# A four-layer decoder on one core: the swapped halves of rotated keys and queries by DMA in place of second projections, a row key mask, and one bias by TensorE

## The chip, the cores and the metric

The kernel runs on one core of one Trainium2 chip. The metric is the device time of one execution in microseconds. The kernel before took 4182.84 us, the median of three runs (4170.82 to 4194.0).

## The reference

The program computes a decoder of four layers on 128 sequences of 64 tokens, 128 features each, 8192 tokens in all, in float32. Every layer has a self-attention or a recurrent block, a cross-attention or a second attention, and a feed-forward part or a mixture of experts; each result is added to the tokens and normalised (post-norm). The change touches the attentions with 16 heads of 8 features. With the projections q, k and v of a sequence they all compute

```
rot(x)  = x * cos + swap(x) * sin        (where the attention rotates)
S       = rot(q) rot(k)^T / sqrt(8) + mask
out     = softmax(S) v Wo + bias
x       = layernorm(x + out)
```

`swap` exchanges features: neighbours 2i and 2i+1 in layer 0 and in layer 3, and the two halves of the 128 features in layer 2. The sign of the sine is in its table. Layer 0's self-attention rotates and is causal; its cross-attention has normalised heads, rotates, and is not masked. Layer 1's cross-attention masks keys by a row of 64 flags per sequence; layer 2's self-attention rotates and is causal, with biases; layer 3's cross-attention rotates normalised tokens and contexts, is masked by keys as well, and normalises the output of its heads.

## The kernel before, in words

All tokens stay in the tensor `X`, 64 tiles of 128 tokens by 128 features. One function, `attention`, builds each of the stages with 16 heads of 8: L0a (layer 0, self), L0x (layer 0, cross), L1x and behind it L1f in one block (layer 1, two attentions), L2a and behind it L2x in one block (layer 2), and L3x (layer 3). A pair is two tiles, four sequences; a stage has 32 pairs.

The five engines run the same loop over slots, a software pipeline (`all_pairs`). A slot T holds, on each engine, work of several pairs in an order written out by hand: the preparation of pair T+3 (GpSimd), the projections of pair T+2, the scores of pair T, the turned probabilities and the product with the values of pair T-1, and the output projection and normalisation of pairs T-2 and T-3. Each engine executes its own list in order; `made` is a wait on another engine's count of pairs, `parity_wait` a wait on transfers, and `pace` a semaphore increment.

Per pair, TensorE writes the scores (L550) into four banks, behind the mask: sixteen small causal matmuls (L544) in L0a and L2a, or four of 128 rows and 512 columns with the key mask (L539) in L1x and L3x. VectorE takes the row maximum (L762) and subtracts it (L765), ScalarE takes the exponential (L737), TensorE turns the probabilities (L599), ScalarE copies them (L677), TensorE multiplies by the values (L663), and VectorE divides by the sums (L829). TensorE turns that (L612) and projects it (L652). VectorE adds the residual (L797), which GpSimd has summed with the bias before (`XR`, L474), and normalises the rows (L786).

The rotation: for keys, and then for queries, `fill_projection` makes two projections of 256 columns into one bank, with the weight (L579) and with the weight whose columns are swapped (L581). ScalarE copies both into `RK` (`raw_parts`, L682 without bias, L683 and L684 with it). `rope_product` (L396) multiplies both by the cosine and sine tables: the keys' on VectorE in L0a and L3x, in VectorE's slot T for pair T+2 right behind the subtraction, and on GpSimd in L2a; the queries' always on GpSimd. GpSimd adds the two parts (keys L514, queries L519), at the end of its slot, for pair T+2. SP then issues four transfers of keys (L382) which spread the heads over a block form `KB`, 32 partitions of 1 KB each, and the slot's one or two loads of the context (L359, L370, L375; L365 in L0x). In L3x the context's tile and the tokens' tile are turned and copied one after the other (L561, L697, L566, L700), with a stop of TensorE between them.

Of the kernel before, what the change touches and what calls it, by code (L numbers as in the profile page):

```python
# [10 lines left out]
P = 128  # L11
# [165 lines left out]
def build(nc, io, out):  # L177
    ctx = ExitStack()
    with ctx:
# [74 lines left out]
        def attention(L, q, k, v, o, qs=None, ks=None, bq=None, bqs=None, bk=None, bks=None, bo=None,  # L254
# [5 lines left out]
            turned = ks is not None  # L260
# [3 lines left out]
            rows_on_dve = True  # L264
            XS = mem.sb("XS", [P, 2, 2, D])
            CS, CN = (mem.sb(n, [P, 2, 2, D]) for n in ("CS", "CN")) if turn_c or tally or by_rows else (None, None)
            XR = mem.sb("XR", [P, 2, 2, D])
            XT = mem.sb("XT", [P, 2, 2 * P])
            CT = mem.sb("CT", [P, 2, 2 * P]) if turn_c else None
            CR, CV = (mem.sb(n, [P, 2, 2 * P]) for n in ("CR", "CV")) if raw else (None, None)  # L270
            RA = mem.sb("RA", [P, 2, 2, 2 * P]) if by_rows else None
            RK = mem.sb("RK", [P, 2, 512]) if turned else None
# [41 lines left out]
            bias_row = rowx[:, 0, :] if ln_o else bo  # L314
# [30 lines left out]
            def sync(sp):  # L345
                def slot(T):
# [29 lines left out]
                    if K.ok:  # L376

                        made(sp, "k_roped" if turned else "o_k", K.p + 1)
                        pace(sp, S)
                        made(sp, "scores", K.p - 1)  # L380
                        for b in range(HQ):
                            sp.dma_start(KB[b:P:HQ, K.u, b, :, :].rearrange("p s k -> p (s k)"), KT[b:P:HQ, K.u, :]).then_inc(parity_sem("keys_in", K), 16)  # L382
# [10 lines left out]
            def rope_product(eng, n, tab):  # L393

                parts = RK[:, n].rearrange("p (c s k) -> p c s k", c=2, s=4)
                return eng.tensor_tensor(parts, parts, rope[:, tab:tab + 2, :].unsqueeze(2).to_broadcast([P, 2, 4, SEQ]), ALU.mult)  # L396

            def gpsimd(g):
# [38 lines left out]
                def slot(T):  # L437
# [9 lines left out]
                    if F.ok:  # L447
# [6 lines left out]
                        if not rows_on_dve:  # L454
# [4 lines left out]
                            nc.gpsimd.tensor_tensor(rows_of(F), RB[:, F.u], rs[:, F.u, 1, :].unsqueeze(2).to_broadcast([P, 2, D]), ALU.mult).then_inc(S["out_rows"].sem, 1)  # L459
                    A = T - 2  # L460
# [16 lines left out]
                    if N.ok and not by_rows:  # L477
                        if turn_c:
                            parity_wait(g, "rows_in", N, 16)
                            made(g, "f_tc", N.p - 1)  # L480
# [10 lines left out]
                        if keep is not None:  # L491
                            nc.gpsimd.tensor_tensor(keep[0][:, bass.ds(N.t, 2), :], rows_of(N), keep[1].unsqueeze(1).to_broadcast([P, 2, D]), ALU.add)
                    U = T - 4
# [12 lines left out]
                    M = T + 2  # L506
                    if turned and M.ok:

                        if not products_on_dve:
                            made(g, "o_k", M.p + 1)  # L510
                            rope_product(nc.gpsimd, 0, ck).then_inc(S["gates"].sem, 1)
                        made(g, "gates", M.p + 1)
                        parity_wait(g, "keys_in", M - 2, 16 * HQ)
                        nc.gpsimd.tensor_tensor(KT[:, M.u], RK[:, 0, 0:256], RK[:, 0, 256:512], ALU.add).then_inc(S["k_roped"].sem, 1)  # L514
                        made(g, "o_q", M.p + 1)
                        rope_product(nc.gpsimd, 1, cq).then_inc(S["gates_out"].sem, 1)
                        made(g, "gates_out", M.p + 1)
                        made(g, "scores", M.p - 1)
                        nc.gpsimd.tensor_tensor(QT[:, M.u], RK[:, 1, 0:256], RK[:, 1, 256:512], ALU.add).then_inc(S["q_roped"].sem, 1)  # L519
# [8 lines left out]
            def tensor(pe):  # L528
                def scores(T):

                    made(pe, "q_roped" if turned else "o_k" if by_rows else "o_q", T.p + 1)
                    parity_wait(pe, "keys_in", T, 16 * HQ)
                    made(pe, "shifted", T.p)
                    quarter = lambda r: slice(32 * r, 32 * r + 32)
                    pace(pe, S)
                    if mask is per_tile:
                        mk = mask(T).unsqueeze(2).to_broadcast([P, 2, HQ, SEQ])
                        for r in range(4):
                            nc.tensor.matmul(psS[:, r].rearrange("p (j b) k -> p j b k", j=2), idb[:, :], mk, start=True, stop=False, skip_group_check=True)  # L539
                    if mask is static:  # L540
# [2241 lines left out]
```

## Time and profile before

| | us |
|---|---|
| median of three runs | 4182.84 |
| the profiled execution | 4155.67 |
| its span, first to last instruction | 4153.9 |
| TensorE busy in it | 3530.4 (85%) |
| VectorE busy | 2990.6 (72%) |
| ScalarE busy | 2297.5 (55%) |
| GpSimd busy | 1906.2 (46%) |

The mean granted clock of TensorE is 0.924 of its full 2.4 GHz. The stages with the rotating attentions lie at the start (L0a, up to about 310 us), in the middle (L2a, from about 2530 us) and near the end (L3x, about 3640 to 4010 us). A row of a view in order of time gives start and duration in us, engine, line, operation, output and inputs, count, and in brackets the engine's idle time before it with what released it. PEld is TensorE's loading of weights, beside its matmuls; SPq is SP's own queue, where a row is the issue of a transfer and not the transfer. Shares of busy time are averages over stages with different limits; what one stage's time per pair is, is read from the starts of its row maxima.

### The profile page before, as it was taken

How to read it: one execution, taken by the hardware profiler on the slowest of the kernel's cores; microseconds unless marked ns; L12 is line 12 of the kernel's file. 1: busy time of each engine (PE TensorE's matmuls, PEld its weight loads, DVE VectorE, ACT ScalarE, POOL GpSimd, SP SyncE). 2: the span in 40 equal slices, each digit the busy share in tenths (PEclk: the TensorE clock that was granted, in tenths of full speed). 3: DMA queues.
4: the chain of work that ended last, by engine and by line, in shares of the span. 5: the costliest groups of instructions: out<-in, count | busy, mean ns of one | idle time of the engine just before them, and what ended most of it. 6: DMA issues, size and time to landing. Idle time of an engine off the chain costs nothing. (4 is left out here: it accounts for less than half of the span.)

```text
span 4153.9 us, 127331 instructions
## 1 busy us (share of the span) xinstructions
PE 3530.4 (85%) x46648; PEld 2650.8 (64%) x46648; DVE 2990.6 (72%) x6186; ACT 2297.5 (55%) x3952; POOL 1906.2 (46%) x3001
## 2 busy tenths in 40 slices
PE   8996884788799998999996856999989688879986
PEld 6885763455577775777885635778864344556764
DVE  6886974245699886778883276888877588658875
ACT  5775751334344444767771345777754366456653
POOL 6878956534342111223544434662222355357754
PEclk9997986899899999999995987999989799989998
DMA  2011213677100000110003840001112000000001
GB/s 81 29 55 55 70 48 104 175 197 196 46 17 5 1 0 19 45 45 27 17 15 95 231 131 13 14 14 53 50 42 63 28 1 0 1 26 25 23 10 41
DMA packets 311397, 219.01 MB, mean 53 GB/s; under 512 B 52176, under 2 KB 289744, under 8 KB 310992
## 3 DMA queue, kind: packets, MB, share of 16 engines
q1 hardware_dynamic: 251312, 166.50, 13.8%
q0 software_dynamic: 12288, 25.19, 2.1%
q10 hardware_dynamic: 47520, 23.60, 1.9%
q8 instruction: 177, 2.90, 0.3%
q14 instruction: 100, 0.82, 0.1%
HBM read 131.27 MB, written 54.53 MB: 45 GB/s over the span
## 5 line engine op out<-in xcount | busy, mean ns | idle before, releaser
L762 DVE TENSOR_REDUCE L1x_mx<-L1x_psS 128x32 f32<-128x2048 f32 x64 | 146.7, 2292 | 99.0 <-PE L1x_psS L550 99.0
L1510 DVE TENSOR_TENSOR L0f_G<-L0f_SG,L0f_psH 128x512 f32<-128x512 f32 x106 | 73.0, 689 | 200.1 <-remote 85.9
L762 DVE TENSOR_REDUCE L2a_mx<-L2a_psS 128x32 f32<-128x2048 f32 x64 | 146.7, 2292 | 77.5 <-PE L2a_psS L550 77.5
L2454 POOL TENSOR_TENSOR L1a_rs<-L1a_ag,eps 128x1 f32<-128x1 f32 x64 | 13.0, 203 | 403.5 <-DVE L1a_ag L2619 403.5
L451 POOL TENSOR_TENSOR L1x_rs<-L1x_mv,eps 128x2 f32<-128x2 f32 x64 | 12.5, 195 | 332.9 <-DVE L1x_mv L817 332.9
L1091 POOL DMA_INDIRECT L0f_sorted_x<-X,L0f_IDX x128 | 123.1, 962 | 87.7 <-issue 34.1
L765 DVE TENSOR_TENSOR L2a_PR<-L2a_psS,L2a_mx 128x2048 f32<-128x2048 f32 x64 | 146.7, 2292 | 7.3
L765 DVE TENSOR_TENSOR L1x_PR<-L1x_psS,L1x_mx 128x2048 f32<-128x2048 f32 x64 | 146.7, 2292 | 7.3
L677 ACT ACTIVATE L2a_PT<-L2a_psP 128x512 f32<-128x512 f32 x256 | 146.1, 598 | 2.9 <-PE L2a_psP L599 1.2
L677 ACT ACTIVATE L1x_PT<-L1x_psP 128x512 f32<-128x512 f32 x256 | 145.9, 595 | 2.6 <-PE L1x_psP L599 0.8
L599 PE MATMUL L1x_psP<-W,L1x_PR 128*128 128x128 f32 x1024 | 146.5, 276 | 0.2
L599 PE MATMUL L2a_psP<-W,L2a_PR 128*128 128x128 f32 x1024 | 145.7, 275 | 0.2
L737 ACT ACTIVATE L1x_PR<-L1x_PR 128x2048 f32<-128x2048 f32 x64 | 122.3, 1911 | 36.2 <-DVE L1x_PR L765 36.2
L2543 PE MATMUL L1a_psO<-rest_WO,L1a_OT 128*64 128x128 f32 x2048 | 125.9, 276 | 13.4 <-ACT L1a_OT L2568 6.4
L737 ACT ACTIVATE L2a_PR<-L2a_PR 128x2048 f32<-128x2048 f32 x64 | 122.6, 1915 | 18.6 <-DVE L2a_PR L765 18.5
L2543 PEld LDWEIGHTS L1a_psO<-rest_WO,L1a_OT 128*64 128x64 f32 x2048 | 110.8, 137 | 33.1 <-ACT L1a_OT L2568 33.1
L2477 PE MATMUL L1a_psF<-L1a_XT,rest_WQ 128*128 128x256 f32 x512 | 130.1, 388 | 2.0 <-DVE L1a_KT L2429 2.0
L663 PE MATMUL L2a_psB<-VB,L2a_PT 128*64 128x18 f32 x4096 | 131.1, 212 | 0.0
L663 PE MATMUL L1x_psB<-VB,L1x_PT 128*64 128x18 f32 x4096 | 131.1, 212 | 0.0
L599 PEld LDWEIGHTS L2a_psP<-W,L2a_PR 128*128 128x128 f32 x1024 | 119.5, 142 | 18.0 <-ACT L2a_PT L677 8.0
L599 PEld LDWEIGHTS L1x_psP<-W,L1x_PR 128*128 128x128 f32 x1024 | 117.2, 142 | 21.1 <-ACT L1x_PT L677 13.9
L663 PEld LDWEIGHTS L2a_psB<-VB,L2a_PT 128*64 128x64 f32 x4096 | 124.7, 138 | 7.9 <-issue 0.4
(627 smaller groups left out, 11671.1 us busy)
## 6 DMA issues: line engine op xcount, KB each, us to landing
L0f_WB<-in_w12a SPq DMA_DIRECT2D x53, 312.0 KB
L0f_XB<-L0f_sorted_x SPq DMA_DIRECT2D x53, 256.0 KB
L0f_sorted_y<-L0f_YB ACTq DMA_DIRECT2D x53, 256.0 KB
L1m_WB<-in_w12b SPq DMA_DIRECT2D x37, 321.0 KB
L1m_XB<-L1m_sorted_x SPq DMA_DIRECT2D x37, 256.0 KB
L1m_sorted_y<-L1m_YB ACTq DMA_DIRECT2D x37, 256.0 KB
L0x_VS<-in_ctx SPq DMA_DIRECT2D x64, 128.0 KB, 2.8
KB<-L1x_QK SPq DMA_DIRECT2D x256, 32.0 KB, 1.8
```

Source lines behind the costliest of these rows:

```text
L451: nc.gpsimd.tensor_tensor(rs[:, F.u, 0, :], mv[:, F.u, :, 1], eps[:, 0:2], ALU.add).then_inc(S["var_eps"].sem, 1)
L599: m = nc.tensor.transpose(psP[:, bank, n, :], PR[:, A.u, r, b:b + 2, :].rearrange("p h k -> p (h k)"), ident)
L663: m = nc.tensor.matmul(psB[64 * s:64 * s + 64, (j * HP + b) * VW:(j * HP + b + 1) * VW], PT[:, j, b, 64 * s:64 * s + 64], VB[:, A.u, 2 * j ...
L677: nc.scalar.activation(PT[:, j, 4 * hb:4 * hb + 4, :], psP[:, bank], ACT.Copy).then_inc(S["pt_a"].sem, 1)
L737: nc.scalar.activation(PR[:, T.u], PR[:, T.u], ACT.Exp, scale=scale).then_inc(S["probs"].sem, 1)
L762: nc.vector.tensor_reduce(mx[:, T.u, :], sc, AX, ALU.max).then_inc(S["maxed"].sem, 1)
L765: nc.vector.tensor_tensor(PR[:, T.u].rearrange("p r h k -> p (r h) k"), sc, mx[:, T.u, :].unsqueeze(2).to_broadcast([P, 2 * HEADS, SEQ]), ...
L1091: nc.gpsimd.indirect_dma_start(out=sorted_x[p][:, :], out_offset=bass.IndirectOffsetOnAxis(ap=IDX[:, k, t:t + 1], axis=0), in_=X[:, t, :], ...
L1510: nc.vector.tensor_tensor(G[0:f, J % 2, c, :], SG[0:f, c, :], up, ALU.mult).then_inc(S["g_ready"].sem, 1)
L2454: nc.gpsimd.tensor_tensor(rs[:, A.par, 0:1], ag[:, A.par, 1:2], eps[:, 0:1], ALU.add).then_inc(S["var_eps"].sem, 1)
L2477: m = nc.tensor.matmul(bank[:, 256 * j:256 * j + 256], WQ[:, 2 * k + j, :], XT[:, N.u, :], start=True, stop=True)
L2543: m = nc.tensor.matmul(psJ[64 * s:64 * s + 64, :], OT[:, s, c, :], WO[:, s, c, :], start=c == 0, stop=c == QC - 1, skip_group_check=True)
```

## The change

Second projections go. For keys and queries one projection is made and copied, raw, to `RK[..., 0, ...]`. SP copies it to `RK[..., 1, ...]` with partitions exchanged: two transfers of 64 partitions for `halves` (L2a), eight of 16 partitions with stride 8 for `pairs` (L0a, L3x), each with 2 KB a partition, keys and queries together. `RK` is double-buffered. The key product on VectorE moves to the end of its slot T, behind the division, and waits for the copies of pair T+2. GpSimd's products and sums move from the end of its slot to a place early in it, and one slot later (pair T+1 in slot T). The key transfers of SP in these stages are those of pair T+1, and the copies of pair T+2 are issued behind them.

In L1x the key mask is no longer a 128-row tile: four small transfers per pair bring the mask rows of two sequences to partitions 32r and 32r+1 of `MQ`, and eight matmuls of 32 rows add them. In L3x, which keeps its mask form, the context's and the tokens' tiles are turned into one bank and copied by one instruction of 512 columns. In L0x the bias of the output is added by one TensorE matmul of 256 columns ahead of the output projection, and GpSimd's addition is gone. The diff, cut to its core:

```diff
+            RK = mem.sb("RK", [P, 2, 2, 2, 2 * P]) if turned else None
+            SWAPS = 0 if not turned else 2 if swap == "halves" else 8
...
+            bias_on_pe = by_rows
+            bias_row = rowx[:, 0, :] if ln_o else None if bias_on_pe else bo
...
+                    B = T + 1 if turned else K
+                    if B.ok:
+                        made(sp, "k_roped" if turned else "o_k", B.p + 1)
                         pace(sp, S)
+                        made(sp, "scores", B.p - 1)
                         for b in range(HQ):
+                            sp.dma_start(KB[b:P:HQ, B.u, b, :, :]..., KT[b:P:HQ, B.u, :]).then_inc(parity_sem("keys_in", B), 16)
+                    if turned and K.ok:
+                        made(sp, "o_k", K.p + 1)
+                        pace(sp, S)
+                        made(sp, "o_q", K.p + 1)
+                        for n in range(SWAPS):
+                            dst, src_ = (slice(64 * n, 64 * n + 64), slice(64 - 64 * n, 128 - 64 * n)) if swap == "halves" else (slice(n, P, 8), slice((n + 4) % 8, P, 8))
+                            sp.dma_start(RK[dst, K.u, 1, :, :], RK[src_, K.u, 0, :, :]).then_inc(parity_sem("stored", K), 16)
+                    if mask is by_key and K.ok:
+                        made(sp, "side_made", 1)
+                        pace(sp, S)
+                        for r in range(4):
+                            sp.dma_start(MQ[32 * r:32 * r + 2, K.u], maskk[0:P:SEQ, bass.ds(K.t, 2), :]).then_inc(parity_sem("w_in", K), 16)
...
+                    M = T + 1
+                    if turned and M.ok:
+                        if not products_on_dve:
+                            parity_wait(g, "stored", M, 16 * SWAPS)
+                            rope_product(nc.gpsimd, M, 0, ck).then_inc(S["gates"].sem, 1)
+                        made(g, "gates", M.p + 1)
+                        parity_wait(g, "keys_in", M - 2, 16 * HQ)
+                        nc.gpsimd.tensor_tensor(KT[:, M.u], RK[:, M.u, 0, 0], RK[:, M.u, 1, 0], ALU.add).then_inc(S["k_roped"].sem, 1)
+                        parity_wait(g, "stored", M, 16 * SWAPS)
+                        rope_product(nc.gpsimd, M, 1, cq).then_inc(S["gates_out"].sem, 1)
+                        made(g, "gates_out", M.p + 1)
+                        made(g, "scores", M.p - 1)
+                        nc.gpsimd.tensor_tensor(QT[:, M.u], RK[:, M.u, 0, 1], RK[:, M.u, 1, 1], ALU.add).then_inc(S["q_roped"].sem, 1)
...
+                    if mask is by_key:
+                        mk = MQ[:, T.u].unsqueeze(2).to_broadcast([P, 2, HQ, SEQ])
+                        for s in range(2):
+                            for r in range(4):
+                                nc.tensor.matmul(psS[64 * s:64 * s + 64, r]..., idb[quarter(r), 32 * r + s:32 * r + s + 1].to_broadcast([32, SEQ]), mk[quarter(r)],
+                                                 start=True, stop=False, skip_group_check=True)
...
-                def fill_projection(N, s_, w, ws, done):
-                    m = nc.tensor.matmul(psF[:, 0:256], w, s_[:, N.u, :], start=True, stop=True)
-                    if ws is not None:
-                        m = nc.tensor.matmul(psF[:, 256:512], ws, s_[:, N.u, :], start=True, stop=True)
-                    m.then_inc(S[done].sem, 1)
+                def fill_projection(N, s_, w, done):
+                    nc.tensor.matmul(psF[:, 0:256], w, s_[:, N.u, :], start=True, stop=True).then_inc(S[done].sem, 1)
...
+                        if bias_on_pe:
+                            nc.tensor.matmul(psJ, ident, bo.unsqueeze(1).to_broadcast([P, 2, D]), start=True, stop=False, skip_group_check=True)
...
+                            nc.scalar.activation(CX[:, N.u].rearrange("p c t -> p (c t)"), psF[:, :], ACT.Copy).then_inc(S["o_tx"].sem, 1)
...
-                    M = T + 2
-                    if turned and products_on_dve and M.ok:
-                        made(dv, "o_k", M.p + 1)
-                        rope_product(nc.vector, 0, ck).then_inc(S["gates"].sem, 1)
...
                         nc.vector.tensor_tensor(ON[:, A.u]..., ALU.mult).then_inc(S["normed"].sem, 1)
+                    M = T + 2
+                    if turned and products_on_dve and M.ok:
+                        parity_wait(dv, "stored", M, 16 * SWAPS)
+                        rope_product(nc.vector, M, 0, ck).then_inc(S["gates"].sem, 1)
...
-        run(attention("L0a", Wm("L0q"), Wm("L0k"), Wm("L0v"), Wm("L0o"), qs=Wm("L0qs"), ks=Wm("L0ks"), mask=static, tally=True, arrive=True))
+        run(attention("L0a", Wm("L0q"), Wm("L0k"), Wm("L0v"), Wm("L0o"), swap="pairs", mask=static, tally=True, arrive=True))
```

## Rows read from the trace of the kernel before

**Rows 1.** Busy us (instructions): PE, PEld, DVE, ACT, POOL; then clock, DMA, GB/s.
```profile
80.00:280.00 200.00, 195.88 (x3545) 163.51 (x3529) 178.19 (x309) 141.50 (x245) 171.34 (x354) 1.00 0.09 29
390.00:570.00 180.00, 156.91 (x2944) 131.77 (x2937) 175.55 (x266) 139.00 (x219) 178.04 (x315) 1.00 0.23 70
...
3700.00:3980.00 280.00, 257.37 (x3862) 196.96 (x3870) 247.86 (x455) 189.79 (x361) 194.88 (x301) 1.00 0.08 24
```

**Rows 2.** Row maxima: ns min/median/max, first to last start; L0a, L0x, L3x.
```profile
L762 DVE TENSOR_REDUCE L0a_mx<-L0a_psS x32: 2291/2292/2292, 29.4 to 304.3; 128x32 f32<-128x2048 f32 x32
...
L762 DVE TENSOR_REDUCE L0x_mx<-L0x_psS x32: 2280/2291/2293, 349.7 to 582.7; 128x32 f32<-128x2048 f32 x32
...
L762 DVE TENSOR_REDUCE L3x_mx<-L3x_psS x32: 2291/2292/2293, 3666.8 to 3999.8; 128x32 f32<-128x2048 f32 x32
```

**Rows 3.** In order of time, TensorE, one pair of L0a.
```profile
151.10 0.64 PE L544 MATMUL L0a_psS<-causal,pick 32*64 32x512 bf16 x16
151.53 1.07 PE L550 MATMUL L0a_psS<-KB,L0a_QK 32*64 32x256 f32 x32
...
154.34 0.59 PE L581 MATMUL L0a_psF<-L0a_XT,W 128*128 128x256 f32 x2
154.77 1.04 PE L599 MATMUL L0a_psP<-W,L0a_PR 128*128 128x128 f32 x8
```

**Rows 4.** In order of time, the masked half of L1x.
```profile
1697.79 2.29 DVE L762 TENSOR_REDUCE L1x_mx<-L1x_psS 128x32 f32<-128x2048 f32 x1 [1.79 <-PE L1x_psS L550]
...
1702.43 0.59 DVE L786 TENSOR_SCALAR X<-L1x_RB,L1x_mv,L1x_rs 128x128 f32 x2
...
1704.41 1.04 PE L539 MATMUL L1x_psS<-maskk,idb 128*128 x4
...
1705.38 1.12 PE L550 MATMUL L1x_psS<-KB,L1x_QK 32*64 32x256 f32 x32
...
1706.61 2.29 DVE L762 TENSOR_REDUCE L1x_mx<-L1x_psS 128x32 f32<-128x2048 f32 x1 [1.68 <-PE L1x_psS L550]
```

**Rows 5.** SP's queue in L0a; a row x2 runs on to the next issue.
```profile
204.94 0.46 SPq L382 DMA_DIRECT2D KB<-L0a_QK  x1
...
205.45 1.22 SPq L382 DMA_DIRECT2D KB<-L0a_QK  x2
...
206.08 1.23 SPq L382 DMA_DIRECT2D KB<-L0a_QK  x2
```

**Rows 6.** Transfers by line: KB each, median us from issue to landing.
```profile
L0x_VS<-in_ctx SPq DMA_DIRECT2D x64, 128.0 KB, 2.8
...
KB<-L1x_QK SPq DMA_DIRECT2D x256, 32.0 KB, 1.8
```

**Rows 7.** In order of time, L3x: products, the key sum, the first key transfer.
```profile
3799.99 0.68 DVE L396 TENSOR_TENSOR L3x_RK<-L3x_RK,rope 128x512 f32<-128x512 f32 x1
...
3800.86 0.72 POOL L514 TENSOR_TENSOR L3x_QK<-L3x_RK 128x256 f32<-128x256 f32 x1 [1.77 <-DVE L3x_RK L396]
...
3801.64 1.28 POOL L396 TENSOR_TENSOR L3x_RK<-L3x_RK,rope 128x512 f32<-128x512 f32 x1
3801.74 0.47 SPq L382 DMA_DIRECT2D KB<-L3x_QK  x1
```

**Rows 8.** In order of time, VectorE, one pair of L2a.
```profile
2699.45 2.29 DVE L762 TENSOR_REDUCE L2a_mx<-L2a_psS 128x32 f32<-128x2048 f32 x1 [1.03 <-PE L2a_psS L550]
...
2704.10 2.10 DVE L786 TENSOR_SCALAR X<-L2a_RB,L2a_mv,L2a_rs 128x128 f32 x2
...
2708.72 2.29 DVE L762 TENSOR_REDUCE L2a_mx<-L2a_psS 128x32 f32<-128x2048 f32 x1 [0.87 <-PE L2a_psS L550]
```

**Rows 9.** In order of time, TensorE and VectorE, one pair of L0x.
```profile
450.19 0.43 PE L612 MATMUL L0x_psP<-W,L0x_ON 128*128 128x128 f32 x2 [0.64 <-DVE L0x_ON L829]
...
456.09 1.12 PE L550 MATMUL L0x_psS<-KB,L0x_QK 32*64 32x256 f32 x32
...
457.42 2.29 DVE L762 TENSOR_REDUCE L0x_mx<-L0x_psS 128x32 f32<-128x2048 f32 x1
```

More of the change, by code:

```diff
@@ L259, in attention @@
             by_rows = tables is not None
-            turned = ks is not None
+            turned = swap is not None
             turn_c = cross and norm is not None and not by_rows
@@ L264, in attention @@
             rows_on_dve = True
+            MQ = mem.sb("MQ", [P, 2, 2, SEQ], BF16) if mask is by_key else None
             XS = mem.sb("XS", [P, 2, 2, D])
@@ L492, in slot @@
                             nc.gpsimd.tensor_tensor(keep[0][:, bass.ds(N.t, 2), :], rows_of(N), keep[1].unsqueeze(1).to_broadcast([P, 2, D]), ALU.add)
+                    if mask is by_key and T.i is None and T.c == -4:
+                        nc.gpsimd.memset(MQ[:, :, :, :], 0.0).then_inc(S["side_made"].sem, 1)
                     U = T - 4
@@ L712, in slot @@
                         elif turned:
[L713 to L714 removed]
+                            made(act, "k_roped", N.p - 1)
+                            pace(act, S)
+                            nc.scalar.activation(RK[:, N.u, 0, 0], psF[:, 0:256], ACT.Identity, bias=bk if bk is not None else zero).then_inc(S["o_k"].sem, 1)
                         else:
@@ L725, in slot @@
                         if turned:
-                            made(act, "q_roped", N.p)
-                            raw_parts(1, (bq, bqs)).then_inc(S["o_q"].sem, 1)
+                            made(act, "q_roped", N.p - 1)
+                            pace(act, S)
+                            nc.scalar.activation(RK[:, N.u, 0, 1], psF[:, 0:256], ACT.Identity, bias=bq if bq is not None else zero).then_inc(S["o_q"].sem, 1)
                         else:
@@ L2658, in build @@
         row_roots()
-        run(attention("L3x", wp[:, 0, :], wp[:, 2, :], wp[:, 4, :], wp[:, 5, :], qs=wp[:, 1, :], ks=wp[:, 3, :], bq=colx[:, 0:1], bqs=colx[:, 1:2],
-                  bk=colx[:, 2:3], bks=colx[:, 3:4], cq=4, ck=0, cross=True, norm="ln", mask=per_tile, ln_o=True))
+        run(attention("L3x", wp[:, 0, :], wp[:, 2, :], wp[:, 4, :], wp[:, 5, :], swap="pairs", bq=colx[:, 0:1],
+                  bk=colx[:, 2:3], cq=4, ck=0, cross=True, norm="ln", mask=per_tile, ln_o=True))
         channel_mix()
```

79 lines of the change are left out of this document (29 added, 50 removed).

## The prediction

> **What bounds the kernel now.** I read first the busy time by stretch, for three of the five attentions [rows 1], then the first and last start of the row maximum, the first vector instruction of every pair, which gives the time per pair [rows 2], then a pair or two of each stage in order of time, with the transfers' issue and landing [rows 3 to 9].
>
> The rows show a different limit in each stage. In L0a TensorE is busy 195.88 of 200 us and VectorE 178.19; 31 steps from 29.4 to 304.3 make 8.87 us a pair on average [rows 1, 2]. In L2a it is TensorE too: the starts are 9.27 us apart and VectorE idles 0.87 to 1.03 of them for the scores [rows 8]. The masked half of L1x takes 8.82 a pair, and VectorE idles 1.79 of them for TensorE's scores [rows 4]. L3x takes 333/31 = 10.74, with VectorE at 247.86 and TensorE at 257.37 of 280 [rows 1, 2]. L0x is VectorE's: 175.55 of 180 [rows 1]. The granted clock is 1.00 in the three stretches, so this is 2.4 GHz throughout and no term below depends on it.
>
> **The new ring.** The removed matmuls leave TensorE shorter. What is added is a chain that closes on itself once per pair, and its length is the main term. In L0a and L3x the key product for pair T+2 stands at the end of VectorE's slot T and waits for all eight copies of that pair. GpSimd then adds the two halves of the keys, in slot T+1. SP waits for that sum before it issues the four key transfers. Only behind these, on the same in-order queue, come the eight copies of pair T+3, for which VectorE's next product waits. Nothing overlaps in this ring, since each step waits for the one before it, and SP's queue cannot issue the copies early.
>
> Its length from rows: from the end of the product (3799.99 + 0.68 = 3800.67) to the key sum at 3800.86 is 0.19; the sum lasts 0.72 and SP starts 0.16 later, at 3801.74 [rows 7]. Four key transfers go out at 204.94, 205.45, 206.08 and so on: 0.51 to the second, then 0.63 each, 2.40 in all until the next could start [rows 5]. A copy has not been seen; its nearest row is this key transfer, which also goes from strided partitions to strided partitions and is also 32 KB. I take 0.63 for each: seven steps, 4.41, to the start of the eighth. Landing is 1.8 after issue [rows 6], then 0.1 to VectorE and 0.68 for the product [rows 7]. Two waits and two pace increments on SP I estimate at 0.15. Sum: 0.19 + 0.72 + 0.16 + 2.40 + 4.41 + 1.8 + 0.1 + 0.68 + 0.15 = 10.6 us per pair. Bounds on the copy: 0.46, the duration of the first issue in [rows 5], gives 10.6 - 7 x 0.17 = 9.4; 0.70, should fewer partitions with longer rows issue slower, gives 11.1.
>
> The Trainium skill (DMA: Bandwidth & Descriptors, "Issuing engines are not separate DMA queues") says that the sequencer's time to initiate a DMA is usually small relative to the DMA itself. By that rule the eight copies would cost little over one landing. Here one issue is 0.63 and one landing 1.8, so with eight in a row the issue is the larger part; the case in which the rule wins is the second rival below.
>
> **L0a** (+59). Without the ring TensorE would give back two second projections, each 0.43 (154.34 to 154.77) [rows 3]. That is hidden behind the ring, as are ScalarE's shorter evictions: halves of 256 columns in place of 512. GpSimd keeps the same products and sums and has 171.34/22 = 7.8 us of work a pair, under 10.6, so moving its block up costs nothing. At the start pairs 0 and 1 both need copies before the first row maximum, which goes from 29.4 to about 35.5 (the first queries are written near 16.6 with half the projections; 6.2 for eight copies, 1.5 for product and sum, 2.4 for the key transfers, another 6.2, 0.7, and about 2 us of the X and context loads that share SP). Thirty ring turns and a last pair of 8: 35.5 + 30 x 10.6 + 8 = 361.5 to 363 against 304.3: +59. Bounds by the 9.4 and 11.1: +22 and +74.
>
> **L3x** (-3). TensorE gives back 0.86 and the wait between two turned tiles (one eviction of 512 in place of two of 256 with a stop between). ScalarE gives back two evictions. None of it reaches the end while the ring takes 10.6; VectorE's own work is 247.86/26 = 9.5 a pair [rows 1]. The start is about 1 us later, the 30 turns 10.6 for 10.74, the last pair 9.5: -3. Were the ring 9.4, VectorE would bind at 9.6: -33. At 11.1: +12.
>
> **L2a** (-30). Here two copies of 64 contiguous partitions replace eight, GpSimd does the key product, and it waits one slot later. Its ring: 1.28 for the product (GpSimd's for the queries, [rows 7]) + 0.1 + 0.72 + 0.16 + 2.40 + 0.63 + a landing of 2.3 (between 1.8 for 32 KB and 2.8 for 128 KB in short pieces, [rows 6]) + 0.15 = 7.7, under the engines. TensorE: 9.27 - 0.86 and some 0.3 of waiting for the second half of each eviction = 8.1. VectorE: 9.27 less its idle 0.87 to 1.03 [rows 8] = 8.3. I take 8.3, 31 x 0.97 = -30. The normalisation of the rows takes 2.10 here and 0.59 for the same two instructions in L1x [rows 4, 8], while GpSimd multiplies beside it. The moved products may uncover some of that, down to the 8.1 of TensorE (-36), or hit it again; a landing of 2.8 and 0.6 of further latency would make the ring 8.8 (-15). The Trainium skill (SBUF — State Buffer, "Who interferes with whom") says that such a VectorE instruction and a GpSimd one take a shared port pair by turns; the two L786 durations agree with it. Were it wholly freed by the move, VectorE would need 6.8, and TensorE's 8.1 would still bind.
>
> **L1x, masked** (-23). Four 128-row mask matmuls stand 0.97 apart from the scores behind them (1704.41 to 1705.38) [rows 4]. The new eight have the form of L0a's sixteen causal ones, which take 0.43 in groups that run side by side (151.10 to 151.53) [rows 3]: 0.22. TensorE binds, so 0.75 x 31 = -23. The four small row copies per pair cost SP 4 x 0.63 = 2.5 us beside the 2.4 and 0.7 it issues already, 5.6 of 8.1, and are issued two slots before use: nothing, or at worst SP late with the context, +5. Bounds -24 and -15.
>
> **L0x** (+3). GpSimd loses an addition (no gain, VectorE binds), TensorE gains a matmul of 256 columns, 0.43. VectorE's last product ends just before TensorE's output turn at 450.19, and TensorE needs 7.02 from there to the end of the scores (456.09 + 1.12), with VectorE starting at 457.42 [rows 9]: only 0.1 of slack, no wait behind the new matmul to swallow it. Two slots then need 7.62 + 7.57 = 15.2, 7.6 a pair against 233/31 = 7.5 [rows 2]. +3; bounds -4, if GpSimd leaves VectorE's port alone more, and +10.
>
> **Sum**: 59 - 3 - 30 - 23 + 3 = +6 on the profiled execution of 4155.7 us (span 4153.9). That execution is 0.65% under the median of 4182.84; the change is carried over as it is: 4189 us.
>
> **Rivals.** (a) The ring, cheap: copies issue every 0.46 to 0.55. L0a +22 to +40, L3x -33 to -20, the rest as above: 4120 to 4155. For it: one issue behind nothing takes 0.46; against: the three others of each four do not. (b) The ring is no limit, because the copies are over within one landing. L0a 9.04 (its steady pair) - 0.9 = 8.1, about -25; L3x 9.6, -33; others -50: 4075. Against it stands SP's order, in which I see no way round. The rule of the Trainium skill named above (DMA: Bandwidth & Descriptors) would lead here. (c) Slower: the ring with dearer copies, or SP's queue itself as the engine that is full. SP would issue 12 transfers and a load, 12 x 0.63 + 0.38 = 7.9 of 10.6. From about 0.66 a copy the sum turns to a loss beyond measurement: at 0.70 L0a +74, L3x +12, L2a -15, L1x -23 and L0x +3 make +51: 4234. For it: back-to-back issues get slower behind the first, 0.51 then 0.63, and twelve in a row have not been seen. (d) The change doesn't do what it says on the path: TensorE's saving in L2a is hidden by VectorE at 8.3 and L1x alone gains: 4205, inside (c)'s side of the range.
>
> **How the numbers follow.** The forecast (4165 to 4212) 0.48, (a) 0.2, (b) 0.12, (c) 0.15, (d) 0.05. Faster by over 0.5% is below 4162: all of (a) and (b), and a little of the forecast: 0.36. Slower is above 4204: (c), (d) in part, the upper end of the forecast: 0.28. Within 0.5%: 0.36; half a per cent is about what a measurement of this kernel can tell from no change, with three runs spread from 4170.8 to 4194.0. The range leaves out (b) and the far end of (c): 4105 to 4228.
>
> **What would show it.** In L0a and L3x: VectorE idle before the product at L396 until the copies land, starts of the row maximum 10.6 apart, SP issuing twelve transfers with gaps of 0.63, TensorE waiting. In L2a 8.1 to 8.3 a pair, in the masked half of L1x 8.1. It is wrong if the copies' spacing is under 0.55, if VectorE does not wait at L396, or if L2a keeps its 9.27.

## The result and the profile after

The changed kernel takes 4196.25 us, the median of 42 runs (4159.25 to 4225.33), beside 4182.56 for the kernel before, median of 42 runs (4134.65 to 4203.67). The ratio is 1.0039, with a 95% interval of 1.0022 to 1.0057: a change of 0.4%, which is real and smaller than the half per cent that the prediction called measurable. The forecast was 4189.

The profiled execution takes 4174.60 us, its span is 4172.8 (4153.9 before) and the mean granted clock 0.914 (0.924 before). Over the whole span TensorE is busy 3462.9 us for 3530.4, VectorE 2927.0 for 2990.6 and ScalarE 2236.3 for 2297.5. So three engines were relieved of 61 to 68 us each and the kernel became no faster. The question is where that went, and it is answered stage by stage.

The row maxima of the changed kernel, in the columns of [rows 2]:

```profile
L783 DVE TENSOR_REDUCE L0a_mx<-L0a_psS x32: 2226/2228/2292, 36.5 to 366.3; 128x32 f32<-128x2048 f32 x32
L783 DVE TENSOR_REDUCE L0x_mx<-L0x_psS x32: 2279/2291/2292, 411.0 to 650.0; 128x32 f32<-128x2048 f32 x32
L783 DVE TENSOR_REDUCE L1x_mx<-L1x_psS x64: 2290/2292/2293, 1720.9 to 2217.3; 128x32 f32<-128x2048 f32 x64
L783 DVE TENSOR_REDUCE L2a_mx<-L2a_psS x64: 2290/2292/2293, 2579.4 to 3086.5; 128x32 f32<-128x2048 f32 x64
L783 DVE TENSOR_REDUCE L3x_mx<-L3x_psS x32: 2282/2284/2292, 3684.8 to 4018.5; 128x32 f32<-128x2048 f32 x32
```

The two stages that [rows 2] leave out, in the kernel before (L1x counts L1f with it, and L2a counts L2x; in both kernels L1f takes 248.4 to 248.5 us and L2x 249.4, so the whole difference lies in L1x and L2a):

```profile
L762 DVE TENSOR_REDUCE L1x_mx<-L1x_psS x64: 2291/2292/2294, 1647.7 to 2167.8; 128x32 f32<-128x2048 f32 x64
L762 DVE TENSOR_REDUCE L2a_mx<-L2a_psS x64: 2291/2292/2292, 2533.6 to 3069.1; 128x32 f32<-128x2048 f32 x64
```

From first to last start, the last against the first:

| stage | before | after | measured | forecast |
|---|---|---|---|---|
| L0a | 274.9 | 329.8 | +54.9, and +7.1 at its start | +59 |
| L0x | 233.0 | 239.0 | +6.0 | +3 |
| L1x | 520.1 | 496.4 | -23.7 | -23 |
| L2a | 535.5 | 507.1 | -28.4 | -30 |
| L3x | 333.0 | 333.7 | +0.7 | -3 |
| sum | | | +16.6 | +6 |

Two stages gain 52 us for the 53 forecast, and the first attention takes more than that back. The busy time by stretch, in the columns of [rows 1]:

```profile
80.00:280.00 200.00, 165.19 (x2962) 131.13 (x2961) 145.02 (x264) 117.94 (x208) 142.20 (x303) 0.95 0.16 50
3700.00:3980.00 280.00, 241.16 (x3786) 180.88 (x3784) 226.00 (x438) 164.80 (x284) 190.66 (x300) 0.96 0.16 49
```

In L0a no engine is now full: TensorE 165 of 200 us for 196, VectorE 145 for 178, GpSimd 142 for 171 [rows 1]. What sets the pace there is none of them. In order of time, one pair of L0a:

```profile
208.25 0.69 DVE L414 TENSOR_TENSOR L0a_RK<-L0a_RK,rope 128x512 f32<-128x512 f32 x1 [2.64 <-DMA L0a_RK<-L0a_RK]
209.12 0.73 POOL L486 TENSOR_TENSOR L0a_QK<-L0a_RK 128x256 f32<-128x256 f32 x1 [1.49 <-DVE L0a_RK L414]
209.34 2.23 DVE L783 TENSOR_REDUCE L0a_mx<-L0a_psS 128x32 f32<-128x2048 f32 x1
210.00 2.39 SPq L387 DMA_DIRECT2D KB<-L0a_QK  x4
...
212.51 4.95 SPq L395 DMA_DIRECT2D L0a_RK<-L0a_RK  x8
...
217.74 0.38 SPq L363 DMA_DIRECT2D L0a_CS<-in_ctx  x1
218.73 0.69 DVE L414 TENSOR_TENSOR L0a_RK<-L0a_RK,rope 128x512 f32<-128x512 f32 x1 [2.64 <-DMA L0a_RK<-L0a_RK]
219.58 0.73 POOL L486 TENSOR_TENSOR L0a_QK<-L0a_RK 128x256 f32<-128x256 f32 x1 [1.72 <-DVE L0a_RK L414]
219.81 2.23 DVE L783 TENSOR_REDUCE L0a_mx<-L0a_psS 128x32 f32<-128x2048 f32 x1
```

This is the ring of the prediction, and each step can be read off: product 208.25 to 208.94, key sum from 209.12 to 209.85, key transfers from 210.00, copies from 212.51, the eighth of them issued 7 x 0.62 later at 216.8, and 1.9 after that the product of the next turn at 218.73. 218.73 - 208.25 = 10.48, where 10.6 was forecast. VectorE stands idle 2.64 us before each of these products.

The turns in the middle of the stage are all like this one, 10.45 to 10.52. The first eight took 10.75 to 11.67, and three near the end 11.14 to 11.60. There single issues on SP's queue lasted 0.8 to 1.7 us in place of 0.59 (1.51 at 42.8, 1.60 at 49.6, 1.57 at 61.9), 13 of them, together 8.7 us longer; between 120 and 330 us there is none. What makes them slow no run shows.

L3x has the same ring, 3817.16 - 3806.58 = 10.58 a pair. The 10.74 of the kernel before was an average over the stage; its pairs in the middle took 10.83 and 11.09 in turn. So the ring is 0.37 a pair shorter there than what it replaced, 6.8 us over 19 turns, and the stage loses 7.4 at its two ends, where again single issues lasted 1.0 to 1.8:

```profile
3806.58 2.28 DVE L783 TENSOR_REDUCE L3x_mx<-L3x_psS 128x32 f32<-128x2048 f32 x1
...
3816.55 0.69 DVE L414 TENSOR_TENSOR L3x_RK<-L3x_RK,rope 128x512 f32<-128x512 f32 x1 [1.39 <-DMA L3x_RK<-L3x_RK]
3817.16 2.28 DVE L783 TENSOR_REDUCE L3x_mx<-L3x_psS 128x32 f32<-128x2048 f32 x1
```

In L2a, with two copies in place of eight, nothing in the pairs of the middle waits for them (at the start GpSimd did, 4.3 us at the longest). The vector engine waits for TensorE's scores, the pair takes 2713.07 - 2704.73 = 8.34, and the row normalisation, 2.10 in [rows 8], is 0.59:

```profile
2704.73 2.29 DVE L783 TENSOR_REDUCE L2a_mx<-L2a_psS 128x32 f32<-128x2048 f32 x1 [1.11 <-PE L2a_psS L579]
...
2709.26 1.13 SPq L395 DMA_DIRECT2D L2a_RK<-L2a_RK  x2
2709.38 0.59 DVE L802 TENSOR_SCALAR X<-L2a_RB,L2a_mv,L2a_rs 128x128 f32 x2
...
2712.50 1.28 POOL L414 TENSOR_TENSOR L2a_RK<-L2a_RK,rope 128x512 f32<-128x512 f32 x1
2713.07 2.29 DVE L783 TENSOR_REDUCE L2a_mx<-L2a_psS 128x32 f32<-128x2048 f32 x1 [1.23 <-PE L2a_psS L579]
```

In the masked half of L1x the mask is 0.24 ahead of the scores (0.97 in [rows 4]), and TensorE still ends last. This pair, the fifth, takes 1760.16 - 1752.26 = 7.90 and its like in the kernel before 8.70; in the middle of the stage pairs take 8.03 and 8.08 in turn, for 8.82 and 8.97:

```profile
1758.74 0.42 PE L566 MATMUL L1x_psS<-L1x_MQ,idb 32*64 32x512 bf16 x8
1758.98 1.04 PE L579 MATMUL L1x_psS<-KB,L1x_QK 32*64 32x256 f32 x32
1760.16 2.29 DVE L783 TENSOR_REDUCE L1x_mx<-L1x_psS 128x32 f32<-128x2048 f32 x1 [0.99 <-PE L1x_psS L579]
```

### The profile page after: what moved, and what is told of

The parts are those of the page before. It is cut to its first block and busy times, and to the rows that moved or that the text cites. A ratio compares the mean times of both kernels' runs of the same rounds, so it can differ in the third digit from the quotient of the medians.

```text
span 4172.8 us, 127646 instructions
## 1 busy us (share of the span) xinstructions
PE 3462.9 (83%) x46456; PEld 2599.8 (62%) x46456; DVE 2927.0 (70%) x6186; ACT 2236.3 (54%) x3792; POOL 1876.4 (45%) x2970
## 5 line engine op out<-in xcount | busy, mean ns | idle before, releaser
L690 PEld LDWEIGHTS L1x_psB<-VB,L1x_PT 128*64 128x64 f32 x4096 | 124.9, 138 | 7.9 <-issue 0.4
```

The source lines that it names most:

```text
L690: m = nc.tensor.matmul(psB[64 * s:64 * s + 64, (j * HP + b) * VW:(j * HP + b + 1) * VW], PT[:, j, b, 64 * s:64 * s + 64], VB[:, A.u, 2 * j ...
```

## The experiments

One thing is needed for all of them. Between the last row maximum of L0x and the first of layer 1's self-attention lies the mixture of experts of layer 0, which no edit touches. It took 500.2 us in the profile of before, 506.2 in that of after, and from 482.8 to 549.8 in those of the experiments. So the span of one profiled execution says little about an edit; the stages are compared by their own first and last row maxima, and whole kernels by the ratio of their medians. The stages have a spread of their own: L3x, with the same code, took 333.7 us in one profile and 338.5 in another, and L0a, with the same code, 274.9 and 278.1, all of it in its first two steps (10.45 and 8.45 for 6.58 and 9.05). Pairs in the middle of a stage repeat within 0.1.

### Four more copies per pair

```diff
-            SWAPS = 0 if not turned else 2 if swap == "halves" else 8
+            SWAPS = 0 if not turned else 2 if swap == "halves" else 12
+            RX = mem.sb("RX", [P, 2, 2 * 2 * P]) if swap == "pairs" else None
...
-                        for n in range(SWAPS):
+                        for n in range(min(SWAPS, 8)):
...
+                        for n in range(8, SWAPS):
+                            sp.dma_start(RX[slice(n - 8, P, 8), K.u, :], RK[slice(n - 4, P, 8), K.u, 0, :, :]...).then_inc(parity_sem("stored", K), 16)
```

> In L0a and L3x SP issues twelve copies per pair in place of eight; the four more read the same source into a scratch tile and are waited for with the others. Nothing else changes. Theory ring: the pair is as long as SP's issues in a row; four more at 0.62 us each make L0a 10.47 + 2.48 = 12.95 us a pair and L3x 10.6 + 2.5 = 13.1; over 30 pairs each +150 us in the whole, 4325. Rival landing: what VectorE waits for is the copy's way through the transfer engines, which run side by side; four more 32 KB copies cost at most their bytes, 0.1 to 0.3 us a pair, 10 to 20 us in all. Rival engines: the stage is long because the product now stands last in VectorE's slot; four more copies change nothing.

Measured: 4344.6 us (before on the same chip: 4168.39, median of 8 runs). L0a takes 402.6/31 = 12.99 a pair and L3x 407.4/31 = 13.14. In L0a, in order of time:

```profile
229.19 4.95 SPq L396 DMA_DIRECT2D L0a_RK<-L0a_RK  x8
234.20 2.47 SPq L398 DMA_DIRECT2D L0a_RX<-L0a_RK  x4
...
237.91 0.69 DVE L417 TENSOR_TENSOR L0a_RK<-L0a_RK,rope 128x512 f32<-128x512 f32 x1 [5.15 <-DMA L0a_RX<-L0a_RK]
```

Four copies whose data nobody reads cost (12.99 - 10.64)/4 = 0.59 each by the averages of the stage, and VectorE's idle time grows from 2.64 to 5.15, 0.63 a copy; their four issues last 2.47. The time is the serial issue on SP's queue. A landing that hides them, or engines that set the pace, would have left 10.6.

### Half the bytes

```diff
-                            sp.dma_start(RK[dst, K.u, 1, :, :], RK[src_, K.u, 0, :, :])...
+                            if K.i is None and K.p < 2:
+                                sp.dma_start(RK[dst, K.u, 1, :, :], RK[src_, K.u, 0, :, :])...
+                            else:
+                                sp.dma_start(RK[dst, K.u, 1, 0, :], RK[src_, K.u, 0, 0, :])...
```

After the first two pairs the swapped queries are left out, so a copy carries 1 KB a partition in place of 2, and the kernel no longer computes the reference.

> From the third pair of each stage on the copies of the swapped halves carry the keys alone, 1 KB a partition in place of 2; the queries use what an earlier pair left there, so that the rotated queries are not the reference's. The number of copies stays at eight (two in L2a). Theory ring: issue time does not depend on the bytes, so L0a stays at 10.4 to 10.5 us a pair and L3x at 10.5 to 10.6; the whole within 5 us of the changed kernel. Rival landing: with half the bytes the wait of 2.6 us in L0a and 1.4 in L3x before the product shrinks by a fifth or more, 0.4 us a pair and 25 us in all.

Measured: 4185.79 us; L0a 328.1/31 = 10.58 a pair and L3x 330.4/31 = 10.66, for 10.64 and 10.76 in the changed kernel. In L0a:

```profile
212.36 4.95 SPq L398 DMA_DIRECT2D L0a_RK<-L0a_RK  x8
```

Eight issues last 4.95 with 16 KB each as with 32 KB. The bytes weigh 0.06 to 0.1 us of 10.6 (one run); the number of issues is the cost.

### The copies ahead of the key transfers

The block with the key transfers is moved behind the copies, in SP's order; nothing else changes.

```diff
-                    B = T + 1 if turned else K
-                    if B.ok:
...
                     if turned and K.ok:
...
                             sp.dma_start(RK[dst, K.u, 1, :, :], RK[src_, K.u, 0, :, :])...
+                    B = T + 1 if turned else K
+                    if B.ok:
...
```

> SP issues the copies of pair T+2 before the key transfers of pair T+1, in all rotating stages; same transfers, same count, only the order of the two on SP. Theory ring: the old ring (product, key sum, key transfers, copies) is opened, but a new one takes its place: the key transfers of pair T+1 now stand behind copies that wait for the queries of pair T+2. From the division at 6.85 us after a row maximum to the queries of T+2 4.1 us, copies 4.95, key transfers with landing 3.7, scores 1.6: two slots in 21.4, L0a 10.7 a pair; in L3x, where the division comes at 8.6, 23.9 for two slots, 11.9 a pair. Whole: +45, 4240. Rival landing or engines: the order of two batches on SP's queue does not matter, both stages stay within 0.1 us a pair.

Measured: 4702.86 us. L0a takes 497.6/31 = 16.05 a pair, L3x 16.9, and L2a goes from 507 to 626. That order matters is shown, and the size I expected is missed by 5 us a pair. In L0a:

```profile
201.70 1.96 PE L579 MATMUL L0a_psS<-KB,L0a_QK 32*64 32x256 f32 x32
203.78 2.29 DVE L783 TENSOR_REDUCE L0a_mx<-L0a_psS 128x32 f32<-128x2048 f32 x1 [4.49 <-PE L0a_psS L579]
207.59 4.94 SPq L387 DMA_DIRECT2D L0a_RK<-L0a_RK  x8
212.79 2.39 SPq L395 DMA_DIRECT2D KB<-L0a_QK  x4
...
216.52 1.08 PE L573 MATMUL L0a_psS<-causal,pick 32*64 32x512 bf16 x16 [6.10 <-issue]
...
219.42 2.29 DVE L783 TENSOR_REDUCE L0a_mx<-L0a_psS 128x32 f32<-128x2048 f32 x1 [4.46 <-PE L0a_psS L579]
```

This is another ring, closed through TensorE's list, and I had taken it for a chain spread over two slots. The copies of a slot wait for its projections, and TensorE's list has the scores ahead of those projections; the scores wait for key transfers that SP issued behind the copies of the slot before. So one slot holds it all: scores 216.52 to 219.30 (2.8), projections and their evictions 3.9 (203.66 to 207.59), copies 5.2, key transfers to their landing 3.7 (212.79 to 216.52): 15.6, which is 219.42 - 203.78. The granted clock in the stretch 100 to 300 is 0.73. Behind its 6.10 us of idle time TensorE needs 1.08 for the causal matmuls and 1.96 for the scores, in the changed kernel 0.64 and 1.07: the granted clock from 216.5 to 219.3 is 0.50, which is 1.2 GHz, and that lengthens the ring by 1.3.

### Four copies by SP, four by ScalarE

```diff
-                        for n in range(SWAPS):
+                        for n in range(min(SWAPS, 4)):
...
+                    if swap == "pairs" and N.ok:
+                        made(act, "o_q", N.p + 1)
+                        pace(act, S)
+                        for n in range(4, SWAPS):
+                            act.dma_start(RK[slice(n, P, 8), N.u, 1, :, :], RK[slice((n + 4) % 8, P, 8), N.u, 0, :, :]).then_inc(parity_sem("stored", N), 16)
```

> In L0a and L3x four of the eight copies are issued by ScalarE's queue, behind its fourth copy of the probabilities, and four by SP. Theory ring: SP's part of the ring loses four issues, 10.47 - 2.48 = 8.0 us a pair in L0a, so that the engines bind: ScalarE's 6.1 us of work a pair plus four issues of 0.6 make 8.6 to 9.0 in L0a, and VectorE's 9.5 in L3x 9.6 to 9.9. Whole: -50 in L0a and -25 in L3x, 4120. Rival landing: the same bytes and the same number of copies, no gain, and ScalarE is held up: 4200 or more. Rival engines: no gain either.

Measured: 4123.94 us, median of 4 runs (4114.83 to 4143.52), ratio to before 0.9885 (0.9859 to 0.9911). L0a takes 295.1/31 = 9.52 a pair and L3x 308.1/31 = 9.94. In L0a:

```profile
210.83 2.48 SPq L395 DMA_DIRECT2D L0a_RK<-L0a_RK  x4
210.90 2.75 ACTq L759 DMA_DIRECT2D L0a_RK<-L0a_RK  x4
213.58 0.41 SPq L363 DMA_DIRECT2D L0a_CS<-in_ctx  x1
213.70 1.91 ACT L763 ACTIVATE L0a_PR<-L0a_PR 128x2048 f32<-128x2048 f32 x1 [2.41 <-issue]
214.97 0.69 DVE L414 TENSOR_TENSOR L0a_RK<-L0a_RK,rope 128x512 f32<-128x512 f32 x1 [0.96 <-DMA L0a_RK<-L0a_RK]
```

Both queues issue side by side, so eight copies cost the time of four. Part of VectorE's wait, 0.96, stays: the key transfers are issued by 209.85 (four from 207.46, 2.39 long), and SP starts its copies only at 210.83, together with ScalarE, so both now wait for the eviction of the queries. ScalarE's exponential starts 2.41 late, behind its own four issues. L0a stays above the 8.6 to 9.0 that I expected and the 8.87 of before; its pairs in the middle take 9.25 for 9.03. As a whole this kernel is faster than both.

### Second projections again in L0a and L3x, the rest as changed

```diff
-        run(attention("L0a", ..., swap="pairs", mask=static, tally=True, arrive=True))
+        run(attention("L0a", ..., qs=Wm("L0qs"), ks=Wm("L0ks"), mask=static, tally=True, arrive=True))
...
-        run(attention("L3x", wp[:, 0, :], wp[:, 2, :], wp[:, 4, :], wp[:, 5, :], swap="pairs", ...
+        run(attention("L3x", wp[:, 0, :], wp[:, 2, :], wp[:, 4, :], wp[:, 5, :], qs=wp[:, 1, :], ks=wp[:, 3, :], ...
```

> The changed kernel, but layer 0's self-attention and layer 3's cross-attention (L0a, L3x) take their swapped halves from second projections again, as before; L3x keeps the merged turn of context and tokens, and L2a, L1x and L0x keep the change. Theory (the two attentions with eight copies owe their time to the ring alone): L0a goes back to the 8.87 us a pair of before, first to last row maximum 275; L3x is no longer held by the ring and shows what its merged eviction is worth, 10.0 to 10.2 a pair for 10.74 before, 313 (VectorE's own work is 9.5). L0x 239, L1x 496, L2a 507 stay. Sum against before: 0 - 20 + 6 - 24 - 28 = -66, ratio to the kernel before 0.984. Rival (L3x is bound by VectorE and GpSimd together, so that the merge is hidden): L3x 333, the whole -46, ratio 0.989. Rival (some of the loss in L0a comes from the merged start or from the other stages' edits): L0a stays above 290.

Measured: 4121.4 us, median of 4 runs (4101.96 to 4133.95), ratio 0.9878 (0.9832 to 0.9923). First to last row maximum: L0a 274.9, exactly that of before; L1x 495.7, L2a 507.1, L0x 240.2; L3x 314.9, where 313 was expected. One pair of L3x:

```profile
3810.07 0.42 DVE L849 TENSOR_TENSOR L3x_RB<-L3x_psP,L3x_XR 128x256 f32<-128x256 f32 x1
...
3812.55 2.29 DVE L814 TENSOR_REDUCE L3x_mx<-L3x_psS 128x32 f32<-128x2048 f32 x1 [0.33 <-PE L3x_psS L594]
```

The merged turn of context and tokens is worth 333.0 - 314.9 = 18 us by itself (in the middle of the stage 10.32 a pair for 10.97). In the changed kernel the ring and the slow issues at the ends cover all of it. L0a's loss came with the copies and their ring and with no other edit.

### Key mask and bias as before

```diff
-            bias_on_pe = by_rows
+            bias_on_pe = False
...
-                  cross=True, mask=by_key)
+                  cross=True, mask=per_tile)
```

> The changed kernel with two of its smaller edits undone: layer 1's key mask as a 128-row tile again, and layer 0's cross-attention bias added by GpSimd again. Theory (the stages are independent and these two edits are worth what my steps said): L1x with L1f 520 again (+24), L0x 233 again (-6); L0a 329, L2a 507, L3x 334 unchanged; the whole +18 against the changed kernel. Rival for L0x: its +6 comes from the half clock in which it now begins, behind a longer L0a, and not from the matmul of the bias; then L0x stays at 239 and the whole is +24.

Measured: 4231.41 us, one run, beside 4171.13 for the kernel before; that is more than the stages account for, and the mixture of experts alone took 524.9 for 506.2. L1x is 520.2 again (+23.8 against the changed kernel, -23.7 explained), and L3x 338.5 for the 334 expected. L0x is 244.0, where one theory said 233 and the other 239: both fall. Without the matmul of the bias a pair in the middle of L0x takes 7.79 for 7.73, slower and not faster; the rest of the 5 us is single long pairs near both ends, 8.73 and 9.25.

### The best of each part, and what L0x's time is made of

```diff
-            bias_on_pe = by_rows
+            bias_on_pe = False
...
+        run(attention("L0a", ..., qs=Wm("L0qs"), ks=Wm("L0ks"), mask=static, tally=True, arrive=True))
```

with L3x's eight copies on two queues, as in the diff above.

> What each part showed for itself, put together: L0a by second projections as before; L3x by eight copies, four issued by SP and four by ScalarE, with the merged eviction; L2a by two copies; L1x with the row mask; L0x with its bias by GpSimd. Theory (the stages' times add): L0a 275, L0x 233, L1x 496, L2a 507, L3x 308, against before 0 + 0 - 24 - 28 - 25 = -77, ratio 0.9815 to the kernel before. Rival (stages disturb each other by the clock or by the memory): ratio between 0.985 and 0.99, no better than the changed kernel with split queues, 0.9885.

Measured: 4104.65 us, median of 6 runs (4075.35 to 4115.65), ratio 0.982 (0.978 to 0.986). L0a 278.1, L1x 497.0, L2a 504.4, L3x 306.9, and L0x 237.1 for the expected 233. All engines execute in L0x the instructions of the kernel before. The row normalisation on VectorE and the instruction of GpSimd that waits for VectorE's statistics, grouped by line, 450 to 550 us; the kernel before, then this one:

```profile
L786 DVE TENSOR_SCALAR X<-L0x_RB,L0x_mv,L0x_rs 128x128 f32 x26 | 16.5, 675 | 0.0
L451 POOL TENSOR_TENSOR L0x_rs<-L0x_mv,eps 128x2 f32<-128x2 f32 x14 | 2.9, 205 | 0.0
```

```profile
L843 DVE TENSOR_SCALAR X<-L0x_RB,L0x_mv,L0x_rs 128x128 f32 x26 | 20.9, 842 | 0.0
L470 POOL TENSOR_TENSOR L0x_rs<-L0x_mv,eps 128x2 f32<-128x2 f32 x13 | 2.5, 195 | 3.4 <-DVE L0x_mv L874 3.4
```

The same instructions, another time: 20.9 - 16.5 over 13 pairs is 0.34 a pair, and the steady pair went from 7.46 to 7.79. In the kernel before GpSimd doesn't wait for VectorE, so it is full at 7.46 a pair; here it waits 3.4/13 = 0.26 a pair for it.

Two more kernels bear on that. The kernel before with the bias by TensorE as its one edit, which takes GpSimd's addition out with it:

```diff
+                        if bias_on_pe:
+                            nc.tensor.matmul(psJ, ident, bo.unsqueeze(1).to_broadcast([P, 2, D]), start=True, stop=False, skip_group_check=True)
```

> The kernel before with one edit: in layer 0's cross-attention (L0x) TensorE adds the bias of the output and GpSimd's addition is gone. In the traces so far a pair of L0x in the middle of the stage takes 7.46 in the kernel before, 7.79 where the changed kernel's GpSimd does the addition again (its list of instructions there is the one of before), and 7.73 with the matmul; what grows is the pair of row normalisations on VectorE, 1.27 before and 1.55 to 1.65 after, beside other GpSimd work. Theory (where GpSimd's loop stands against VectorE's sets the stage, not the matmul): freed of 0.74 of its 7.46, GpSimd falls into the same place as in the changed kernel: 7.7 to 7.8 a pair, first to last row maximum 239 to 240. Rival (the matmul of 0.43 and its place ahead of the output projection cost what my step said, 0.1 a pair, and the rest comes from another edit): 7.55 to 7.6 a pair, 236. L0a 275, L1x 520, L2a 535 and L3x 333 as before.

Measured: 4160.56 us (before: 4142.51, median of 7 runs). L0x takes 237.2, a steady pair 7.72, L0a 274.8, L1x 520.1, L2a 535.0, L3x 333.1. The same two groups, and the row maximum in the kernel before and here:

```profile
L789 DVE TENSOR_SCALAR X<-L0x_RB,L0x_mv,L0x_rs 128x128 f32 x26 | 20.0, 809 | 0.0
L452 POOL TENSOR_TENSOR L0x_rs<-L0x_mv,eps 128x2 f32<-128x2 f32 x13 | 2.5, 195 | 11.1 <-DVE L0x_mv L820 11.1
```

```profile
L762 DVE TENSOR_REDUCE L0x_mx<-L0x_psS 128x32 f32<-128x2048 f32 x14 | 32.0, 2286 | 0.0
L765 DVE TENSOR_REDUCE L0x_mx<-L0x_psS 128x32 f32<-128x2048 f32 x13 | 29.7, 2285 | 0.4
```

(20.0 - 16.5)/13 = 0.27, and 7.46 + 0.27 = 7.73: the slower normalisation is the whole of the difference. VectorE's other instructions last what they did, and its row maximum waits 0.4/13 = 0.03 a pair for the scores, so next to nothing is left for the matmul. GpSimd, with one addition fewer, waits 0.85 a pair for VectorE. What stands beside the two normalisations changed: in the kernel before GpSimd's products and sums of the rotation (`RA`), 0.58 and 0.77 us; here the sums and the product to `XS`, 0.91, and the products to `XS` and `CN`, 0.71.

And the mix with GpSimd's addition of the residual in L0x ahead of the root of the variances in place of behind it:

```diff
                 def slot(T):
+                    if by_rows:
+                        residual(T - 2 - e)
                     B = T - 3
...
-                    J = T - 2 - e
-                    if J.ok and bias_row is not None:
...
+                    if not by_rows:
+                        residual(T - 2 - e)
```

> The mix with layer 0 by second projections and layer 3 by split queues, with one step moved in layer 0's cross-attention alone: GpSimd adds residual and bias ahead of the reciprocal root of the variances, where it stood behind it. GpSimd's work is unchanged (7.46 a pair). In the mix GpSimd idles 0.2 to 0.3 per pair for VectorE's statistics and a pair takes 7.79. Theory (position of the two loops to each other): the addition of 0.74 fills that wait, GpSimd's loop no longer waits for VectorE, and VectorE's normalisations meet other GpSimd work than in the mix; the pair goes back to 7.46 to 7.6, first to last row maximum 231 to 235 for 237. Rival (VectorE's normalisations last 1.6 whatever stands beside them): 7.79 and 237 as in the mix. The rest as in the mix, ratio to the kernel before 0.980.

Measured: 4051.05 us, median of 4 runs (4047.32 to 4061.28), ratio 0.9772 (0.9734 to 0.9811). L0x takes 235.2 and a steady pair 7.68; the normalisations 19.9 us over the 13 pairs. GpSimd's wait shrank to 1.5 us but did not vanish, so the expected return to 7.46 came only by a third. The intervals of this kernel and of the mix overlap, and 2 us of L0x are no reason for more: of the 59 us between their two profiles 51 lie in the mixture of experts, 482.8 for 533.4. Which of the two is the better is open.

## Why the prediction was right, point by point

**The ring in L0a: right.** Every step came within 0.1 us of its term: 0.18 for 0.19 to the key sum, 0.73 for 0.72, 0.15 for 0.16, 2.51 for 2.40 + 0.15 to the first copy, 7 x 0.62 for 7 x 0.63, and 1.9 for 1.8 + 0.1 from the last issue to the product. The row of a key transfer was the right price for a copy, though its partitions are twice as long. The start was 1 us later than worked out (36.5 for 35.5) and the term was +62 in all for +59. That it came so near has some luck in it: the steady turn is 10.48 for 10.6, 4 us less over thirty turns, and the slow issues at the two ends, which the prediction doesn't have, add 8. The trace shows the wait at the product that the prediction asked for, 19 times in the stretch 80 to 280 (total, times, longest):

```profile
DVE L0a_RK L414 <- DMA L0a_RK<-L0a_RK: 53.4, 19, 3.5
```

The two runs with more and with fewer copies in a row, and the one with half the bytes, leave no other owner.

The rule of the Trainium skill (DMA: Bandwidth & Descriptors, "Issuing engines are not separate DMA queues") says that the time to initiate is usually small relative to the DMA. It does not carry this case: one issue in a row is 0.62 us beside a landing of about 1.8, and eight last 4.95. Its other half, that initiating on several engines at once saves only that time, is what the kernel with split queues used.

**L3x: right.** -3 forecast, +0.7 measured. The terms given there (the start 1 later, thirty turns 0.14 shorter, the last pair 9.5 for 10.74) add up to -4.4 and not -3. And the comparison with an average of 10.74 was luck: the middle gained 6.8 us and the ends lost 7.4. The bound that stood beside it, -33 with VectorE at 9.5 a pair once the ring is gone, is not what lies behind the ring: with second projections a pair takes 10.2, with VectorE busy 217.44 of the 230 us from 3700 to 3930, and with split queues 9.9.

**L2a: right in size, wrong in one of its two reasons.** -28.4 for -30, by TensorE at 8.34 a pair for the 8.1 to 8.3 forecast. But the prediction put VectorE at 8.3 beside it and took that. The 2.10 us of the normalisation fell to 0.59, so VectorE's own work fell to 8.34 - 1.23 = 7.1. The prediction named this (6.8 if wholly freed) and didn't take it; the time is the same, since TensorE binds. Its rival (d), a saving hidden by VectorE at 8.3, is no rival, since the forecast itself takes 8.3. The rule of the Trainium skill that the prediction cites (SBUF — State Buffer, "Who interferes with whom"), a shared port pair that such instructions of VectorE and GpSimd lock by turns, fits both durations; that the port is the cause no run shows by itself.

**L1x: right.** -23.7 for -23; undone, it gave 23.8 back. No wait for the four row copies shows, in TensorE's waits from 1730 to 1960.

**L0x: sign right, mechanism wrong.** The step that failed is the matmul of 256 columns that TensorE gains, for which the prediction saw only 0.1 of slack (its rows give 457.42 - 457.21 = 0.2). The matmul costs next to nothing on the path (0.03 a pair in the kernel that has it alone), and the two kernels without it are no faster (7.79 for 7.73). VectorE is the limit, as the prediction said; what it left out is that VectorE's own list can grow. The two normalisations of a pair took 1.27 us in the kernel before and 1.54 to 1.61 in those that were grouped above, and +3 came near +6 by another cause, which is luck. In [rows 1] GpSimd stands at 178.04 of 180 us beside VectorE's 175.55, so both were full and I read one of them; which of the two made the 7.46 is not separated by any run. The bound of -4, "if GpSimd leaves VectorE's port alone more", had the sign wrong: relieving GpSimd moved its list against VectorE's, and the normalisations got longer. The theory that L0x pays for a start at half clock falls too: its first 20 us have a granted clock of 0.58 in the kernel before and 0.68 in the changed one, the slower of the two, and 0.59 in the kernel with second projections, which takes 240.2.

**The sum.** +6 forecast; the stages show +16.6, the medians +13.7. The 11 us between forecast and stages are L0a +3, L0x +3, L3x +4 and L2a +2, less 1 in L1x; most of L0a's and L3x's are the slow issues at the ends of the two stages, which the prediction put at nothing.

## What to carry to other kernels

When an exchange by DMA takes the place of arithmetic, count its issues, not its bytes, and walk the new chain once around: product, sum, issue, landing, product, with all that the same queue issues between. If it closes on itself once per iteration its length is the new floor, and the arithmetic saved is worth nothing under it; two transfers per iteration were free here, eight on one queue cost the first attention 55 us, and moving four of them to a second queue gave 35 of these back. And taking work from an engine whose instructions lengthen another's need not help: in L0x GpSimd had one addition fewer and VectorE's pair became 0.27 us longer. Compare pairs in the middle of a stage, too, and not only the average: L3x hid a gain in the middle under a loss at its ends.

## What the runs showed of the hardware that was not expected

- A transfer from partitions to partitions of SBUF takes 0.62 us to issue in a row of eight on SP's queue, with 16 KB or 32 KB, and 2.75/4 = 0.69 from ScalarE's queue; two queues issue at the same time. In the first and last turns of L0a and L3x single issues took 0.8 to 1.8; the cause is open.
- Two row normalisations took 2.10 us in L2a beside GpSimd's product, and 0.59 when GpSimd's products moved to an earlier place of its slot.
- In L0x the same lists of instructions on TensorE, GpSimd and ScalarE ran at 7.46 us a pair in the kernel before and at 7.79 in two others. The two differ in where GpSimd stands against VectorE. What decides which of the two a stage falls into was not found.
- A ring that makes TensorE wait goes with a lower granted clock: 1.00 in L0a before, 0.95 after (0.83 to 1.00 in stretches of 20 to 60 us), 0.73 in the stretch 100 to 300 with the copies ahead of the key transfers. The turns after stay at 10.45 to 10.52 through it, since that ring does not pass through TensorE; the other does, and pays 1.3 us a turn.
